# Expert tiles of one conv and mixture-of-experts block cut into 100 full slots of 256 rows and 42 slots of two 128-row tiles

## The edit

The slots become 142. The first 100 are full tiles of 256 rows of one pair, as before; the other 42 hold two tiles of 128 rows, each with its own pair of experts, for which the first layer's products are 128 columns wide and twice as many. The pads of each region shrink from 256 to 128 rows. Rows of a slot are loaded by two transfers with an address each. The loops are unrolled by four slots in place of six; row buffers and output buffers both form a ring of four. The weights lie in one tensor, and TensorE's register instructions read the experts once for each slot and add the base addresses in groups ahead of the products. The order of two of the three products of the second layer is exchanged.

```diff
-TILE = 256
-HALVES = TILE // P
+TILE = P
+HALVES = 2
 REGION = TOKENS + 2 * TILE
 EMPTY_ROW = NP // 2 * REGION
 ROWS = EMPTY_ROW + TILE
-SLOTS = TOKENS // TILE + NP
-UNROLL = 6
-OUT_SLOTS = 3
+SLOTS = (TOKENS // TILE + NP) // HALVES
+UNROLL = 4
 OUT_BUFS = 4
-ROUNDS = SLOTS // UNROLL
-GROUP = 3
-WINDOW = GROUP + 1
-GROUPS = UNROLL // GROUP
-COLS = GROUPS * WINDOW
-ENTRY = GROUPS + UNROLL
-assert SLOTS % UNROLL == 0 and UNROLL % OUT_SLOTS == 0 and ROUNDS <= P and ROWS < 2 ** 24
-assert P * (E * E) ** WINDOW <= 2 ** 31 and (E * E) ** WINDOW <= 2 ** 24
+ROUNDS = -(-SLOTS // UNROLL)
+TAIL = SLOTS - (ROUNDS - 1) * UNROLL
+PAIRED = 25
+BINS = 2 * NP
+COLS = HALVES * UNROLL
+ENTRY = UNROLL + COLS
+assert TOKENS // TILE + NP == SLOTS * HALVES and 0 < TAIL < UNROLL and ROUNDS <= P and ROWS < 2 ** 24
+assert (E * E) ** HALVES <= 2 ** 24
+assert HALVES * TILE * (PAIRED * UNROLL - 1) + NP * (HALVES * TILE - 1) < TOKENS
...
+BLOCK_BYTES = E * EXPERT_BYTES
+B2_BLOCK = 2 * FC
+WEIGHTS_AT = 16512
+EXPERT_DIGIT = [[6, 9], [0, 3]]
...
         row_in = [take(HALVES * ROW).rearrange("p (a c) -> p a c", a=HALVES) for _ in range(UNROLL)]
-        expert_out = [take(HALVES * C).rearrange("p (a c) -> p a c", a=HALVES) for _ in range(OUT_SLOTS)]
-        xhl = [take(TILE).bitcast(F16) for _ in range(2)]
-        xh, xl = ([a[:, n * TILE:(n + 1) * TILE] for a in xhl] for n in range(2))
-        h32 = [take(FC * TILE) for _ in range(2)]
-        hh = [[take(FC * TILE // 2).bitcast(F16) for _ in range(2)] for _ in range(2)]
-        hl = [[take(FC * TILE // 2).bitcast(F16) for _ in range(2)] for _ in range(2)]
+        expert_out = [take(HALVES * C).rearrange("p (a c) -> p a c", a=HALVES) for _ in range(UNROLL)]
+        xh = [take(TILE).bitcast(F16) for _ in range(2)]
+        xl = [take(TILE).bitcast(F16) for _ in range(2)]
+        h32 = [take(HALVES * FF) for _ in range(2)]
+        hh = [[take(HALVES * FF // 2).bitcast(F16) for _ in range(2)] for _ in range(2)]
+        hl = [[take(HALVES * FF // 2).bitcast(F16) for _ in range(2)] for _ in range(2)]
...
-        returned = [sem(f"returned{s}") for s in range(OUT_SLOTS)]
+        returned = [sem(f"returned{s}") for s in range(UNROLL)]
...
-                engine.dma_start(rows_dram[bass.ds(start, TILE), :].rearrange("(a p) c -> p a c", p=P),
-                                 pad_tile[:].unsqueeze(1).broadcast_to([P, HALVES, ROW])).then_inc(written, 16)
-
-        def given_back(i, s):
-
-
-            return i * (UNROLL // OUT_SLOTS * HALVES * 16) + s // OUT_SLOTS * HALVES * 16
-
+                engine.dma_start(rows_dram[bass.ds(start, TILE), :], pad_tile[:]).then_inc(written, 16)
...
-            def tile_rows(i, s):
-                start = sp.value_load(table[0:1, bass.ds(i * ENTRY + (GROUPS + s), 1)], min_val=0, max_val=ROWS - TILE)
-
-                wait(sp, returned[s % OUT_SLOTS], given_back(i - 1, s + OUT_SLOTS))
-                sp.dma_start(row_in[s], rows_dram[bass.ds(start, TILE), :].rearrange("(a p) c -> p a c", p=P)
-                             ).then_inc(row_loaded[s], 16)
+            def slot_rows(i, s):
+                if not (isinstance(i, int) and i == 0):
+                    sp.wait_ge(returned[s], i * (HALVES * 16))
+                for n in range(HALVES):
+                    start = sp.value_load(table[0:1, bass.ds(i * ENTRY + (UNROLL + HALVES * s + n), 1)],
+                                          min_val=0, max_val=ROWS - TILE)
+                    sp.dma_start(row_in[s][:, n, :], rows_dram[bass.ds(start, TILE), :]).then_inc(row_loaded[s], 16)
 
             for s in range(UNROLL):
-                tile_rows(0, s)
-            with sp.Fori(1, ROUNDS) as i:
+                slot_rows(0, s)
+            with sp.Fori(1, ROUNDS - 1) as i:
                 for s in range(UNROLL):
-                    tile_rows(i, s)
-
-
-            for s in range(OUT_SLOTS):
-                sp.wait_ge(returned[s], SLOTS // OUT_SLOTS * HALVES * 16)
+                    slot_rows(i, s)
+            for s in range(TAIL):
+                slot_rows(ROUNDS - 1, s)
+
+
+            for s in range(UNROLL):
+                sp.wait_ge(returned[s], (ROUNDS - (s >= TAIL)) * HALVES * 16)
...
-                pe.wait_ge(row_loaded[slot], (i + s // UNROLL) * 16 + 16)
-
-                for a in range(HALVES):
-                    mm = pe.transpose(banks[:, 6 + s % 2, a * P:(a + 1) * P], row_in[slot][:, a, 0:C], ident)
+                pe.wait_ge(row_loaded[slot], (i + s // UNROLL) * (HALVES * 16) + HALVES * 16)
+                for n in range(HALVES):
+                    mm = pe.transpose(banks[:, 6 + s % 2, n * P:(n + 1) * P], row_in[slot][:, n, 0:C], ident)
                 mm.then_inc(tile_turned, 1)
 
-            def layer1(i, s, offsets):
+            chosen = [[[pe.alloc_register(f"expert{r}{n}{m}") for m in range(2)] for n in range(HALVES)] for r in range(2)]
+            def read_experts(i, s):
+                packed = pe.value_load(table[0:1, bass.ds(i * ENTRY + s, 1)])
+                for n in range(HALVES):
+                    for m in range(2):
+                        pe.reg_alu(chosen[s % 2][n][m], packed, EXPERT_DIGIT[n][m], ALU.arith_shift_left)
+                for n in range(HALVES):
+                    for m in range(2):
+                        pe.reg_alu(chosen[s % 2][n][m], chosen[s % 2][n][m], (E - 1) * EXPERT_BYTES, ALU.bitwise_and)
+
+            def address(expert, block, low, last_first):
+                register = pe.alloc_register()
+                base = WEIGHTS_AT + block * BLOCK_BYTES + low * (EXPERT_BYTES // 2) + (EXPERT_BYTES // 2 - 2) * last_first
+                pe.reg_add(register, expert, base)
+                return register
+
+            def weight(register, block, low, last_first):
+                more = WEIGHTS_AT + (EXPERT_BYTES // 2 - 2) * last_first
+                base = more + block * BLOCK_BYTES + low * (EXPERT_BYTES // 2)
+                at = pe.snap(register, donate=True, min_val=base, max_val=base + (E - 1) * EXPERT_BYTES,
+                             guaranteed_mod_val=base % EXPERT_BYTES, out_of_modulus=EXPERT_BYTES)
+                return weights[:, bass.ds(at - more, EXPERT_BYTES // 2)].bitcast(F16)
+
+            def layer1(i, s, paired):
                 r = s % 2
                 pe.wait_ge(xl_ready, upto(i, s, more=1))
-                for m, off in enumerate(offsets):
+                for m in range(2):
                     wait(pe, gelu_ready, upto(i, s, 2, m - 1))
-                    for c in range(FC):
-                        o = hidden(m, c)
-                        hi, lo = w1[c][:, bass.ds(off, P)], w1[c][:, bass.ds(off + P, P)]
-                        pe.matmul(o, hi, xh[r], start=True, stop=False)
-                        pe.matmul(o, hi, xl[r], start=False, stop=False)
-                        mm = pe.matmul(o, lo, xh[r], start=False, stop=True)
+                    for n in range(1 if paired else HALVES):
+                        at = [[address(chosen[r][n][m], c, low, True) for low in range(2)] for c in range(FC)]
+                        part = slice(0, HALVES * P) if paired else slice(n * P, (n + 1) * P)
+                        for c in range(FC):
+                            o = hidden(m, c)[:, part]
+                            hi, lo = (weight(at[c][low], c, low, True) for low in range(2))
+                            pe.matmul(o, hi, xh[r][:, part], start=True, stop=False)
+                            pe.matmul(o, hi, xl[r][:, part], start=False, stop=False)
+                            mm = pe.matmul(o, lo, xh[r][:, part], start=False, stop=True)
                     mm.then_inc(h_ready, 1)
 
-            def layer2(i, s, offsets):
+            def expert_half(s, n, m, c, hi, lo):
+                a, b = (part[s % 2][m][:, (c * HALVES + n) * P:(c * HALVES + n + 1) * P] for part in (hh, hl))
+                o = result(s, n, m)
+                pe.matmul(o, a, hi, start=False, stop=False, skip_group_check=True)
+                pe.matmul(o, b, hi, start=False, stop=False, skip_group_check=True)
+                return pe.matmul(o, a, lo, start=False, stop=c == FC - 1, skip_group_check=True)
+
+            def layer2(i, s, paired):
                 r = s % 2
 
-                for m, off in enumerate(offsets):
-                    both = banks[:, 4 + r, :].rearrange("p (n t c) -> p n t c", n=HALVES, t=2)[:, :, m, :]
-                    bias = b2hl[:, bass.ds(off, C)].unsqueeze(1).broadcast_to([P, HALVES, C])
-                    if m == 0:
-                        wait(pe, tile_out, upto(i, s, more=-1))
-                    pe.matmul(both, ones_hl, bias, start=m == 0, stop=False, skip_group_check=True)
+                for m in range(2):
                     pe.wait_ge(split_lo, upto(i, s, 2, m + 1))
-                    for c in range(FC):
-                        hi, lo = w2[c][:, bass.ds(off, C)], w2[c][:, bass.ds(off + C, C)]
-                        for n in range(HALVES):
```

(180 more changed lines are left out.)

24 lines of the change are left out of this document (13 added, 11 removed).

## The program it belongs to

```python
def reference(x, conv weights, ffn weights):
    # gate: channel layer norm v, then v * sigmoid(w2 @ relu(mean_c(v) * w1 + b1) + b2)
    x = x + _L0_conv_ref(_ln_c(x), L0_conv_w1, L0_conv_b1, L0_conv_w2, L0_conv_b2)
    t = _to_tokens(x)                                   # (32, 1024, 128)
    ...
    logits = xt @ Wr + br; probs = softmax(logits)      # 8 experts
    top_p, top_idx = jax.lax.top_k(probs, 2)
    weights = top_p / top_p.sum(axis=-1, keepdims=True)
    xe = xn[None] * ln_g[:, None] + ln_b[:, None]       # xn: token layer norm
    h = gelu(einsum('end,edh->enh', xe, W1) + b1)       # hidden size 512
    y = einsum('enh,ehd->end', h, W2) + b2
    out = (weights[:, :, None] * sel).sum(axis=1)       # sel: y of the two chosen experts
    ...
    t = t + out
    return _from_tokens(t, like=x)
```

## Where the time went without the edit

| what | value |
|---|---|
| median of 3 runs | 1612.8 us |
| profiled execution, time | 1614.37 us |
| profiled execution, span | 1612.7 us |
| mean granted TensorE clock | 0.851 |
| PE busy | 1324.5 us (82%) |
| DVE busy | 1255.3 us (78%) |
| ACT busy | 781.7 us (48%) |
| POOL busy | 727.6 us (45%) |

### Its profile

How to read it: one execution, slowest core, us unless ns; L and a number is a source line. 1 busy time by engine, 2 the same in 40 slices (tenths; PEclk the granted TensorE clock), 3 DMA queues, 4 the chain that set the end, 5 groups by cost and what they waited for, 6 DMA issues and landing times.

```text
span 1612.7 us, 47322 instructions
## 1 busy us (share of the span) xinstructions
PE 1324.5 (82%) x13620; PEld 1132.2 (70%) x13621; DVE 1255.3 (78%) x3711; ACT 781.7 (48%) x1542; POOL 727.6 (45%) x653
## 2 busy tenths in 40 slices
PE   2964666676676518999999999999999999999655
PEld 1333444444444317999999999999999999999644
DVE  5379999989989846888888788888788888788543
ACT  1364546556555414555555555555555555555333
POOL 0056565555655652444444444444444444445300
PEclk9975566665665658999999999999999999999876
DMA  6021232323323241111111111111111111110299
GB/s 182 14 92 56 103 106 94 115 100 98 117 99 99 78 123 45 48 43 45 44 44 43 47 44 42 45 46 44 46 43 42 44 42 44 44 35 21 88 389 361
DMA packets 98618, 131.28 MB, mean 81 GB/s; under 512 B 16029, under 2 KB 69429, under 8 KB 98587
## 3 DMA queue, kind: packets, MB, share of 16 engines
q1 hardware_dynamic: 64603, 73.34, 15.0%
q0 software_dynamic: 18608, 35.36, 6.6%
q10 hardware_dynamic: 15376, 22.19, 3.8%
HBM read 59.26 MB, written 58.45 MB: 73 GB/s over the span
## 4 chain that ended last, share of the span: by engine, by line
PE 70%; DVE 14%; issue 5%; DMA 5%; ACT 4%; SPq 1%; DVEq 1%; POOL 0%; POOLq 0%; ACTq 0%
PE banks L547 9%; PE banks L567 9%; PE banks L569 9%; PE banks L568 9%; PE banks L549 9%; PE banks L548 8%; PE banks L504 5%; DMA arena<-expert_out 3%; DVE arena L761 3%; PE banks L518 3%; PE banks L536 2%; PE banks L560 2%; PE banks L493 1%; DVE small L761 1%; DVE bn L828 1%
## 5 line engine op out<-in xcount | busy, mean ns | idle before, releaser
L1158 POOL DMA_INDIRECT expert_out<-arena x312 | 427.0, 1369 | 491.1 <-DVE arena L764 429.2
L569 PE MATMUL banks<-w2hl,arena 128*128 x2496 | 434.3, 219 | 0.0
L567 PE MATMUL banks<-w2hl,arena 128*128 x2496 | 434.3, 219 | 0.0
L568 PE MATMUL banks<-w2hl,arena 128*128 x2496 | 434.2, 219 | 0.0
L761 DVE TENSOR_TENSOR arena<-arena 128x1024 f16<-128x1024 f32 (+2 forms) x352 | 396.5, 1126 | 11.9
L1137 POOL DMA_INDIRECT sorted_rows<-arena,pos x256 | 262.1, 1024 | 286.8 <-issue 157.0
L713 ACT ACTIVATE arena<-banks 128x1024 f32<-128x1024 f32 x312 | 319.5, 1024 | 142.8 <-PE banks L549 142.2
L547 PE MATMUL banks<-arena,w1hl 128*128 128x256 f16 x1248 | 341.6, 274 | 1.7 <-issue 0.3
L549 PE MATMUL banks<-arena,w1hl 128*128 128x256 f16 x1248 | 341.4, 274 | 0.0
L548 PE MATMUL banks<-arena,w1hl 128*128 128x256 f16 x1248 | 341.4, 274 | 0.0
L1079 DVE CAST arena<-arena 128x1024 f16<-128x1024 f32 x312 | 215.7, 691 | 157.7 <-ACT arena L713 157.7
(11 more groups left out here) (136 smaller groups left out, 1855.8 us busy)
## 6 DMA issues: line engine op xcount, KB each, us to landing
arena<-sorted_rows SPq DMA_DIRECT2D x156, 132.0 KB, 2.2
arena<-in_x SPq DMA_DIRECT2D x32, 512.0 KB, 3.7
residual<-arena SPq DMA_DIRECT2D x32, 512.0 KB, 3.0
arena<-expert_out SPq DMA_DIRECT2D x32, 512.0 KB, 7.3
out<-arena ACTq DMA_DIRECT2D x32, 512.0 KB, 6.2
expert_out<-arena POOLq DMA_INDIRECT x312, 2.3
residual<-in_L_ffn_W ACTq DMA_DIRECT2D x8, 512.0 KB, 9.3
sorted_rows<-arena,pos POOLq DMA_INDIRECT x256
```

The source lines that it names most:

```text
L567: pe.matmul(o, a, hi, start=False, stop=False, skip_group_check=True)
L568: pe.matmul(o, a, lo, start=False, stop=False, skip_group_check=True)
L569: mm = pe.matmul(o, b, hi, start=False, stop=c == FC - 1, skip_group_check=True)
L1158: pool.indirect_dma_start(tokens_dram[:, :], bass.IndirectOffsetOnAxis(ap=row_in[s][:, n, TOKEN:TOKEN + 1].bitcast(U32), axis=0), expert_o ...
```

## Expected

The prediction took the ring of four row buffers, with the clock falling in its pauses, to bound the kernel: 142 slots x 9.3 = 1321 us, 426 more than before, so 1613 + 426, about 2040 us, range 1880 to 2110.

## Measured

The edit cost 20.8% of the run time.

The changed kernel takes 1948.6 us (median of 4 runs, 1945.3 to 1950.4) against 1613.4 us before. The ratio is 1.208, with a 95% interval of 1.2055 to 1.2105, so it is 335 us slower. Of the four runs of the kernel before, three took 1611.7 to 1614.0 us and one was slow at 2050.6 us; the ratio is of the fast ones. The forecast was 2040 us, in a range of 1880 to 2110.

The account below looks back on a forecast made before the run.

Parts of the forecast that it names:

- TensorE bounds the slots before, at 5.74 us: Slots of the kernel before: TensorE goes from one slot's transposes to the next in 5.74 us without a gap, 895 us for 156.
- Two steps, then a pause: Slots after the change: with four row buffers TensorE runs two steps, then waits about 5 us.
- The chain of 11.0 us: Way back to a row buffer, from second layer's end through scatters, address reads and issues to the load's landing: 11.0 us.
- The clock falls in each pause, and the first step takes 8.2 us: TensorE's slots after the change: if each pause lowers the clock, a pair's first step takes about 8.2 us, mean step 9.6.
- The sum by these two terms: Slots after the change: mean step 9.6 us, taken as 9.3 for faster scatters; 142 slots make 1321 us, 426 more than before.
- The mixed slots are about even, and TensorE's slots stay 5.74 us: The 42 mixed slots: twice as many first-layer products of half the width, about even; one TensorE step stays 5.74 us.
- the strongest way to the other side: Row buffers return within one step, TensorE stays gap-free, 14 slots are saved: about 1535 us; chance of faster by over 0.2%: 0.05.
- Pads and table, a few us: Around the slots: pads halve and the table's arithmetic grows, both a few us.

## Looking back

### Why the prediction was right in its mechanism and its range, and 91 us too high

The main cause of the slowdown is the ring of row buffers, cut from six to four. A row buffer is reloaded only after the results of its slot have been scattered. With four buffers the order of work on TensorE leaves one step of 5.74 us between the end of a slot's second layer and the transposes that need the reloaded buffer; the way there (weighted sums, two scatters, wait, two address reads, two issues, landing) takes 9.7 us. So TensorE waited 3.6 us in the mean ahead of every second slot, and its granted clock, 1.00 in the slots before, was 0.89 in the mean, as it fell to half in the pauses. With six buffers in the changed kernel three output buffers and the rest of the change as it was, the time was 1592.8 us instead of 1948.6: the ring costs 356 us. The old kernel with its rings at four took 1937.5 us instead of 1614.3, in a single run.

- **TensorE bounds the slots before, at 5.74 us.** Right. It ran almost without a gap through the slots (busy 878 of the 880 us from 620 to 1500 us), in steps of 5.74 us and 5.79 in the mean. The mean step after the change was 8.69 us: 142 of these (1234 us) against 156 of 5.79 (903 us) make 331 us of the 335 measured.
- **Two steps, then a pause.** Right. The pauses, 2.6 to 5.6 us and 3.5 in the median, stand ahead of the transposes of every second step, and the landing of rows ends each. The forecast had about 5 us.
- **The chain of 11.0 us.** Too long; it is 9.7 us. The forecast took the two scatters at the speed they had in the kernel before, 1.19 and 1.69 us; in the pair measured after they took 0.97 and 1.05 us. The wait for the second scatter ended 5.84 us after the second layer, where the forecast had about 7. The forecast named faster scatters, but allowed only 0.3 us a step for them, and put them down to a VectorE at rest. That reason doesn't hold alone: with six buffers in the changed kernel VectorE was busy 76% of the time in the slots, against 81% in the kernel before, and a scatter still took 1.04 us in the mean against 1.37. The chain is the larger of the two terms that were mis-sized. The load of half the rows also lands a little sooner, 1.8 against 2.2 us: 66 KB in place of 132 KB save 0.4 us and not half.
- **The clock falls in each pause, and the first step takes 8.2 us.** Right in kind, too large. TensorE was idle from 1010.3 us, the granted clock fell from 1.00 to 0.50 within the window from 1013 us and was full again from 1017 us, and the step took 7.35 us; over the full slots it was 7.7 us in the mean. Some 3 us of the step shown ran at half clock, where the forecast's 8.2 us stands for about 5, as at the start of the slots in the kernel before. The Trainium skill, in "TensorE: Matmul & The Clock Gate", section "Loop structure matters more than you think", warns that a loop in which products wait for a DMA falls back to the low clock; here this trace agrees. With 22 products that nobody reads in each pause the mean granted clock in the slots was 0.99 in place of 0.89 and the kernel took 1864.3 us, so the clock is worth at least 84 us of the loss.
- **The sum by these two terms.** The forecast had 9.6 us a step, shaded to 9.3. With the sizes of the pair shown it is (9.70 + 7.35) / 2 = 8.5 us, with the means of the full slots (9.8 + 7.7) / 2 = 8.75 us, and the mean of all steps is 8.69 us. 142 x (9.3 - 8.69) = 87 us, nearly the whole distance of 91 us to the forecast.
- **The mixed slots are about even, and TensorE's slots stay 5.74 us.** Wrong, though the pauses hide most of it: in the changed kernel a mixed slot took 8.85 us in the mean and a full one 8.75. With six buffers a full slot takes 6.05 us and a mixed one 6.3 us. The products themselves keep their spacing (56 ns for 128 columns, in old and new kernel; the Trainium skill's "TensorE: Matmul & The Clock Gate", section "Wait — 56ns, not 53.3ns?", has 55.6 ns at the high clock, and the trace agrees). The growth stands around the transposes, where TensorE's sequencer works on registers. Of the 0.31 us of a full slot, 0.09 us lie ahead of the transposes, where the experts are now read for each slot in place of every third, and 0.21 us between them and the first product, where eight register additions form addresses. That the additions cost these 0.21 us is read from the order of the code and wasn't tried. The read was: with the experts read twice for each slot the six-buffer kernel took 1699.3 us, 106 us more. A second read costs 0.75 us, a first one at most the 0.09 us but for the first step of a loop's turn; that the products queued ahead cover it is how this is read. The Trainium skill's "DMA: Bandwidth & Descriptors", section "Latency and other measured facts", puts the floor of a tensor load at about 600 ns; the 0.75 us measured here are for one table read and eight register instructions, and no run here separates them. So the strongest way to the other side, 1535 us with a gap-free TensorE, was out of reach too: with the waits gone the kernel took 1592.8 us, and 56 of the 80 us that 14 slots are worth went into longer steps.
- **Pads and table, a few us.** Right: the first transposes of the slots came at 603.95 us in place of 608.34, the second at 606.15 in place of 609.35.

A mixed step is 0.25 us longer still. In the step looked at, 0.19 us of that stand ahead of the transposes (0.33 us from the last product, against 0.14 in a full step); whether the doubled address sums or the larger number of products cause it wasn't tried.

### What to carry to other kernels

Before a ring of buffers is made shorter, walk its whole way back, from the last reader to the landing of the next load, sequencer work and both DMA latencies included, and count how many steps the order of work leaves for it. Here the way took 9.7 us, three steps gave 17.2 us of room and one gave 5.7. When a chain exceeds its room, every item on it is worth time, even two address reads on an idle engine (120 us here), and pauses of about 3 us cost more than their length, as TensorE's granted clock fell to half in them. A register read that looks free may be covered just once by the queued products: here the first cost at most 0.09 us and the second 0.75.

### What the runs showed of the hardware that was not expected

- A second read of one table entry with eight register instructions, at a step's boundary, cost TensorE 0.75 us (1699.3 against 1592.8 us). The products queued before it covered the first one but for at most 0.09 us.
- An indirect scatter of 128 rows kept GpSimd busy 0.97 us at its shortest. Its mean was 1.37 us in the kernel before, 1.00 in the changed one and 1.04 in the changed one with six buffers, with VectorE busy 81, 54 and 76% of the time in the slots. So it doesn't simply follow how busy VectorE is; what lengthens it stays open.
- In the pause shown the clock was still full for 3 us after the last product. In the old kernel with rings of four it was full all through a pause of 2.12 us and fell to 0.50 only after the transposes had started, and that step took 7.67 us; after a pause of 2.27 us it didn't fall, and the step took 6.02 us. So pauses of almost the same length cost nothing or 1.65 us more.
